# A four-layer graph network on one core: engine loops of the later stages written out as straight programs

**Profiler page.** The page is one execution under the profiler, slowest core; times in us unless marked ns, Lnnn a source line. Parts: engine busy times, 40 slices in busy tenths (PEclk is TensorE's granted clock), DMA queues, the critical chain, the costliest instruction groups (busy, mean ns, idle before and its releaser), DMA issues.

```text
span 2171.1 us, 43500 instructions
## 1 busy us (share of the span) xinstructions
PE 2087.4 (96%) x14080; PEld 1477.0 (68%) x14080; DVE 1762.4 (81%) x3583; ACT 1346.9 (62%) x1651; POOL 695.9 (32%) x384
## 2 busy tenths in 40 slices
PE   8999899979999999998999999999999999999997
PEld 3444588858888888886666666666666666666664
DVE  5998889958888888875888887878878788788885
ACT  0000377744454454434688887878878788788786
POOL 1222332310000000004634554544454545454421
PEclk9999999989999999999999999999999999999998
DMA  9888799957677776756422222222222222222200
GB/s 366 315 299 294 263 359 363 337 203 264 247 274 258 247 283 251 255 173 207 133 69 83 65 71 90 69 72 59 87 68 82 69 67 90 59 83 64 81 10 5
DMA packets 104538, 365.27 MB, mean 168 GB/s; under 512 B 9088, under 2 KB 31104, under 8 KB 100352
## 3 DMA queue, kind: packets, MB, share of 16 engines
q1 hardware_dynamic: 103680, 362.20, 47.7%
q0 software_dynamic: 768, 2.10, 0.3%
HBM read 353.78 MB, written 10.49 MB: 168 GB/s over the span
## 4 chain that ended last, share of the span: by engine, by line
PE 79%; DVE 9%; issue 5%; POOL 2%; ACT 2%; DMA 1%; DVEq 1%; SPq 1%; ACTq 0%; POOLq 0%
PE turned L806 20%; PE pair L787 11%; PE sums L823 11%; PE pair L622 10%; PE turned L685 5%; PE turned L694 5%; PE sums L694 5%; DVE low L1254 3%; PE pair L589 3%; PE pair L587 3%; PE pair L588 3%; DVE score L1484 1%; PE sums L832 1%; POOL rstd L1086 1%; POOL var_e L1084 1%
## 5 line engine op out<-in xcount | busy, mean ns | idle before, releaser
L806 PEld LDWEIGHTS turned<-ident,score 128*128 128x128 f32 x4096 | 464.6, 143 | 196.4 <-issue 106.6
L806 PE MATMUL turned<-ident,score 128*128 128x128 f32 x4096 | 594.5, 281 | 1.6 <-ACT probt L1042 1.5
L1033 ACT ACTIVATE score<-score,negmax 128x2048 f32<-128x2048 f32 x256 | 515.0, 2012 | 25.5 <-DVE negmax L1534 25.0
L1042 ACT COPY probt<-turned 128x512 f32<-128x512 f32 x704 | 396.9, 588 | 170.1 <-PE turned L806 166.9
L787 PE MATMUL pair<-keys,qs 128*128 128x512 f32 x1024 | 373.2, 446 | 28.5 <-DVE qmax L1484 25.1
L1484 DVE CUSTOM_DVE_ANT_0 score<-pair,mask 128x1024 f32<-128x1024 f32 x256 | 311.9, 1220 | 61.5 <-issue 41.5
L1484 DVE CUSTOM_DVE_ANT_0 score<-pair,xb 128x1024 f32<-128x1024 f32 x256 | 312.0, 1219 | 29.1 <-PE pair L787 16.0
L1084 POOL TENSOR_SCALAR var_e<-mv 128x2 f32<-128x2 f32 (+1 forms) x48 | 38.5, 801 | 884.5 <-DVE mv L1425 463.0
L823 PE MATMUL sums<-probt,xa 128*32 128x256 f32 x4096 | 300.8, 389 | 0.0
L1492 DVE COPY probt<-turned 128x512 f32<-128x512 f32 x320 | 219.6, 686 | 98.9 <-PE turned L806 97.9
L1142 POOL TENSOR_SCALAR mask<-rows 128x1024 bf16<-128x1024 f32 x64 | 232.7, 3636 | 107.7 <-DMA rows<-in_adj_rows 102.4
(11 more groups left out here) (139 smaller groups left out, 2747.3 us busy)
## 6 DMA issues: line engine op xcount, KB each, us to landing
raw<-in_adj_cols SPq DMA_DIRECT2D x128, 1024.0 KB, 4.9
rows<-in_adj_rows SPq DMA_DIRECT2D x32, 2048.0 KB, 7.7
cols<-in_adj_cols SPq DMA_DIRECT2D x128, 512.0 KB, 4.3
rows<-in_adj_rows SPq DMA_DIRECT2D x128, 512.0 KB, 4.4
qs<-q_dram SPq DMA_DIRECT2D x128, 64.0 KB
q_dram<-q_out SPq DMA_DIRECT2D x8, 512.0 KB, 4.2
rest_in<-rest_dram SPq DMA_DIRECT2D x16, 256.0 KB, 2.7
xa<-in_x SPq DMA_DIRECT2D x4, 512.0 KB, 10.7
```

The lines of the kernel that those rows point to most:

```text
L806: mm = pe.transpose(turned[slot][:, m * P:(m + 1) * P], score[s % 2][:, t * P:(t + 1) * P], ident[:, :])
L1033: act.activation(score[s % 2][:, m], score[s % 2][:, m], ACT.Exp, bias=negmax3[:, s % 2:s % 2 + 1], accum_out=den3[:, h, half_, i:i + 1]). ...
L1042: act.copy(probt[:, 4 * q:4 * q + 4, i * P:(i + 1) * P], turned[take[s % STEPS, q][1] % 2][:, :].rearrange("p (m n) -> p m n", m=4))\
```

**Old kernel.**

| | before |
|---|---|
| median of 3 runs | 2173.41 us |
| the profiled execution | 2173.09 us, its span 2171.1 us |
| instructions recorded | 43500 |
| TensorE matmul busy | 2087.4 us (96%) |
| VectorE busy | 1762.4 us (81%) |
| ScalarE busy | 1346.9 us (62%) |
| GpSimd busy | 695.9 us (32%) |
| chain that ended last, by engine | PE 79%, DVE 9%, issue 5%, POOL 2%, ACT 2% |
| VectorE, L1484 with xb: idle before | 61.5 us, of it issue 41.5 |
| instruction queue q8 | 28 packets, 0.46 MB |
| instruction queue q14 | 62 packets, 0.51 MB |

**Reference program.**

```python
# layer 0: a = alpha; A' = a*A with (1-a) added on the diagonal
x = layernorm(x + relu((inv_deg[:, None] * A_prime @ x) @ W.T + b))
# layer 1
x = layernorm(x + relu(adj @ (x @ kernel) + bias))
# layer 2
adj_norm = dis[:, None] * adj * dis[None, :]
attn = softmax(beta * cosine_similarity(x) * adj, axis=1)
x = layernorm(x + (adj_norm @ x - x) + sigmoid(alpha) * (attn @ x - x))
# layer 3: four heads of 32 channels
q, k, v = x @ Wq + bq, x @ Wk + bk, x @ Wv + bv        # split into heads
alpha = softmax(where(adj == 0, -inf, q @ k.T / sqrt(32)))
out = alpha @ v
x_r = x @ Ws + bs
beta = sigmoid(concat([out, x_r, out - x_r]) @ Wb)
x = layernorm(x + beta * x_r + (1 - beta) * out)
```

**Modification.** Every `Fori` of the layers after the first two becomes a Python loop, so the engines get straight programs and every wait compares with a constant. The `apart` helper, which incremented a semaphore that nobody reads so that an instruction stands between a wait and what follows, goes from all places, also those in layers 0 and 1.

```diff
-def apart(eng, passed):
-    eng.sem_inc(passed, 1)
...
 def lagged(eng, n, lag, body, first=2):
-    for j in range(first):
-        body(j, j % 2)
-    with eng.Fori(first // 2, n // 2) as t:
-        for b in range(2):
-            body(2 * t + b, b)
-    for j in range(n, n + lag):
+    for j in range(n + lag):
         body(j, j % 2)
...
-        passed_dve, passed_pool, passed_sp = (sem(f"passed_{e}") for e in ("dve", "pool", "sp"))
...
-            with sp.Fori(2, HC - 1) as jj:
+            for jj in range(2, HC - 1):
                 body2(jj, 0)
...
                         sp.wait_ge(diff_pool, 2 * jj)
-                        apart(sp, passed_sp)
                         sp.wait_ge(dots_done, 4 * jj)
-                        apart(sp, passed_sp)
...
-            with sp.Fori(1, HC - 1) as jj:
+            for jj in range(1, HC - 1):
                 step3(jj)
...
-            with pe.Fori(1, HC) as jj:
+            for jj in range(1, HC):
                 for s in range(STEPS):
                     step3(jj, s)
...
-            with act.Fori(1, HC) as jj:
+            for jj in range(1, HC):
                 for s in range(STEPS):
                     step3(jj, s)
...
             def inverse_root(out, tmp, in_, least, op, n, sem_, count):
 
-                apart(pool, passed_pool)
...
-            with pool.Fori(0, (HC - 2) // 2) as t:
+            for t in range((HC - 2) // 2):
                 step3(2 * t + 1, 1)
                 step3(2 * t + 2, 0)
...
                         dve.wait_ge(turn_d, at["dve"])
-                apart(dve, passed_dve)
                 m = slice(k * QW, (k + 1) * QW)
...
-            with dve.Fori(1, HC // 2) as t:
+            for t in range(1, HC // 2):
                 for b in range(2):
                     for s in range(STEPS):
                         step3(2 * t + b, b, s)
```

**Forecast.** The prediction took TensorE to bound layers 2 and 3; about 29 us for six jumps back and 2 us for markers and register arithmetic, 31 us off 2173.41, gave 2142 us, range 2130 to 2162.

**Outcome.** Faster: a run takes 2.3% less time than it did.

The kernel takes 2124.55 us (median of 4 runs, 2123.39 to 2125.15) against 2173.41 us: a ratio of 0.9774, 95% interval 0.9757 to 0.9791, or 48.9 us less. The profiled execution took 2123.39 us, its span 2121.6 us (before 2171.1). The forecast was 2142 us, in a range of 2130 to 2162.

The account below looks back on a forecast made before the run.

Parts of the forecast that it names:

- TensorE bounds layer 3 and stops once in every pass of VectorE's loop: Layer 3: TensorE busy 19.98 of 20 us, except once a pass, idle 3.39 us behind VectorE's 5.80 us stop.
- The jump back is the cause, by fetched code or by register arithmetic: VectorE's layer-3 loop top: the 5.80 us stop is code coming in again or wait registers worked out; either goes.
- Six stops of 4.9 us, 29 us: Layer 3: seven passes have six jumps back, each costing about 4.9 us, so about 29 us saved.
- The sum: Cost of one layer-3 stop on TensorE: 3.4 idle + 0.3 score products + 0.8 transposes + 0.4 next products, about 4.9 us.
- the 0.73 us of the pair of score products: TensorE after a layer-3 stop: the pair takes 0.73 us where it took 0.48, put down to the lower clock.
- The other engines' jumps leave no hole: TensorE's and ScalarE's own loop jumps leave no hole in the stretches between; no saving counted there.
- their straight programs might stop at fetches: Layers 2 and 3: 1.5 us for each of TensorE's 30 blocks, 45 us, kernel about 2187 us; slower had 0.06.
- Markers and register arithmetic sit mostly in waits of engines that are not the bound, 2 us: Marker increments and register arithmetic sit mostly in waits of engines that don't bound the kernel; removing them saves 2 us.

**Why the gain was larger than forecast.**

**The main cause** is the fetch of code after a jump back: 34.0 of the 49.5 us by which the span became shorter. VectorE's layer-3 loop, two blocks and 557 recorded instructions long, lost 5.3 to 5.8 us at each of its six jumps, and TensorE stood 3.4 us of that and then worked at a lower granted clock (0.91 over the 20 us around a jump, 1.00 beside it and after the change). With only that loop written out the kernel took 2136.18 us for 2171.35. With the loop kept but a body of 283 instructions (one block a pass, block 0's masks for all) it took 2138.66 us, with 13 jumps and no hole; the packets of code on queue q14 in 980 us fell from 41 to 5. With 1105 instructions and two jumps it took 2150.39. At each of the eight jumps that pay, a packet of code starts 3.5 to 4.0 us after the jump and VectorE goes on 1.8 us behind its start.

The page "Runtime: NRT & Kernel Launch" of the Trainium skill (section Instruction fetch mechanics) says that a taken branch whose target isn't in the current two-page window forces a fetch before execution goes on, and gives the instruction memory as 512 instructions for most engines and 2048 for TensorE. The trace agrees: bodies of 557 and 1105 recorded instructions pay on VectorE, 283 and 309 don't, and TensorE's 1314 don't; no length between 309 and 557 was tried on VectorE. The page names this as one reason why kernels prefer full unrolling.

Point by point:

- *TensorE bounds layer 3 and stops once in every pass of VectorE's loop.* Right. After the change the stretches that held the stop are full, at a granted clock of 1.00.
- *The jump back is the cause, by fetched code or by register arithmetic.* Right as far as it went; the packets of code in the holes, and the 13 jumps without one over the shorter body, decide for the fetch.
- *Six stops of 4.9 us, 29 us.* A little small. The loop without holes saved 32.7 us, 5.5 us a stop; four stops fewer saved 21.0 us, 5.2 a stop. The sum ended too early: behind the products that it counts, the next four transposes and the product that closes the head were slower too, 0.85 and 0.48 us for 0.59 and 0.37. And the 0.73 us of the pair of score products, of which it put 0.3 down to the lower clock, is what a pair also takes in front of the hole at a clock of 1.00, after a pause of 0.03 us:

```profile
1293.94 0.73 PE pair L787 x2
1294.67 0.59 PE turned L806 x4
...
1316.03 0.85 PE turned L806 x4
1316.88 0.48 PE sums L832 x4
```

- *The other engines' jumps leave no hole.* Right: 0.12 us on TensorE, 0.23 on ScalarE. That their straight programs might stop at fetches also didn't happen: with 112 packets on code queue q8 for 28 (16 KB each), TensorE is busy 19.88 us or more in every 20 us from 1100 to 2080 us, at a clock of 1.00. With all loops straight and the markers kept layer 3 took 1.2 us more than with VectorE's alone straight (1045.1 for 1043.9), so no cost of the straight programs over about 1 us shows there.
- *Markers and register arithmetic sit mostly in waits of engines that are not the bound, 2 us.* This is the step that failed. Had these two cost the 2 us they were given, the time would be about 2131 us, inside the range of 2130 to 2162. With all loops straight and the markers kept, the kernel took 2134.14 us, so the markers stand for 7 us in layer 3 alone (1045.1 us against 1038.2) and up to 10 in all. With only the marker ahead of each masked quarter put back it took 2133.35 us, 5.2 us more in layer 3, all of it in the one of a block's four heads that holds VectorE's chain of dot products. VectorE isn't the bound on average, but behind such a chain of small dependent instructions it has nothing queued, and TensorE's next score products start 0.29 and then 0.42 us later. There each sequencer instruction is on the path: from the chain's last read to the next masked quarter 0.44 us before, 0.30 without register values, 0.12 without the marker too.

The sum by the traces: 34.0 us holes (from layer 3's first closed head to its last, 1081.1 us before, 1047.1 with one block a pass), 2.0 register values and the loops' own instructions (1045.1 with all loops straight and markers kept), 6.9 markers (1038.2 after), and 6.2 ahead of layer 3's first closed head (1077.3 to 1071.1), 49.1 of the span's 49.5 us. So markers and register arithmetic took 8.9 us of layer 3 where the forecast had 2, and the holes 34.0 where it had 29. The last 6.2 can't be divided, and their cause is open: of them 3.0 came with the loops straight and the markers kept, but two programs that are equal up to layer 3 differed there by 5.6 us. What the kernel takes with its loops kept and the markers gone wasn't tried.

**What to carry to other kernels.**

Count the instructions of a hardware loop's body, for each engine, and look behind its jump: a loop that fits costs 0.1 to 0.3 us a pass, one that doesn't costs over 5 us, and the hole is put down to "issue". Either write it out or make the body shorter; here one block a pass gave 32.7 us, two thirds of the whole gain, in a kernel that used block 0's masks for every block; one that alternates the masks in a body that short wasn't written. And a helper instruction between a wait and its user cost time here only where the engine had nothing queued and the bound engine needed its next result: look at it behind every chain of small dependent steps.

**What was not expected of the hardware.**

- The hole depends on the program around the loop: VectorE's same layer-3 loop, with every other loop of the kernel written out, had a second hole of 2.50 us after the first of 6.07, and the kernel took 2193.48 us against 2171.88 with every loop kept. Each hole ends 1.7 to 2.0 us behind the start of a packet of code; why there are two, and why the first is up to 1 us longer, is open.
- Straight code for all engines was free to the resolution of this trace: 1.15 MB of code on queue q8 between 1100 and 2080 us against 0.08 before, and TensorE was busy 19.88 us or more in every 20 us of it.

```profile
q8 instruction: 70, 1.15, 0.5%
q14 instruction: 34, 0.28, 0.1%
```
